# The residual of a cross-attention block: added by VectorE after the product, instead of by TensorE inside it

## What was changed

The product with the identity is gone, and the first chunk's product starts the accumulation. VectorE adds `x_bo` to the PSUM bank and writes the sum to `x2n` in SBUF. The second norm reads its statistics from `x2n` and normalises it from there. ScalarE's two copies of the residual are gone. The semaphore `x2n_done` is now raised by VectorE's addition.

```diff
@@ project(t), TensorE
                     scores_read(pe, 2 * NT - 1)
-                    pe.wait_ge(xbo_done, 1)
-                nc.tensor.matmul(ps[:, PV_BANKS[t], 0:D], ident, x_bo[:, t, :], start=True, stop=False)
                 for c in range(NC):
...
                     mm = nc.tensor.matmul(ps[:, PV_BANKS[t], 0:D], pt[:, c, t * P:(t + 1) * P],
-                                          vw[:, c * P:(c + 1) * P], start=False, stop=c == NC - 1)
+                                          vw[:, c * P:(c + 1) * P], start=c == 0, stop=c == NC - 1)
@@ ScalarE
-            def residual(t):
-
-                act.wait_ge(xn2_done, t + 1)
-                nc.scalar.activation(x2n[:, t, :], ps[:, PV_BANKS[t], 0:D], ACT.Copy).then_inc(x2n_done, 1)
-
...
             read_x2(0)
-            residual(0)
...
                     read_x2(1)
-                    residual(1)
@@ VectorE
             def residual_rows(t):
-                return ps[:, PV_BANKS[t], 0:D]
+                return x2n[:, t, :]
...
             def second_norm_statistics(t):
                 dve.wait_ge(pv_done, t + 1)
+                dve.wait_ge(xbo_done, 1)
+                nc.vector.tensor_tensor(x2n[:, t, :], ps[:, PV_BANKS[t], 0:D], x_bo[:, t, :],
+                                        ALU.add).then_inc(x2n_done, 1)
+                dve.wait_ge(x2n_done, t + 1)
                 statistics_of(residual_rows, (t,), ln2, ln2_step, 2 * t, var2_done)
```

## The program it belongs to

```python
# x: (4, 512, 128), context: (4, 77, 128), 16 heads of 64, 8 experts of 512, top 2
a = _layernorm(x)                                   # mean 0, variance 1, eps 1e-5
q, k, v = a @ Wq.T, context @ Wk.T, context @ Wv.T  # per head
attn = softmax(q k^T * 64 ** -0.5)
x = x + (attn v) @ Wo.T + bo                        # the residual that is moved
n = _layernorm(x)
w = softmax over the two largest of (n @ W_router + b_router)
x = x + sum over e of w[e] * (relu(n @ W1[e] + b1[e]) @ W2[e] + b2[e])
```

## The kernel as it stood

| what | value |
|---|---|
| median of 3 runs | 63.16 us |
| the profiled execution's own time | 63.08 us |
| its span on the slowest core | 61.3 us (the cores: 60.4 to 61.3) |
| TensorE matmul busy | 55.9 us, 91% |
| ScalarE busy | 33.1 us, 54% |
| VectorE busy | 27.6 us, 45% |
| GpSimd busy | 13.0 us, 21% |
| the chain that ended last, by engine | PE 75%, DMA 11%, issue 3%, ACT 3%, DVE 2% |

### One profiled run, no edit

How to read it: one execution, slowest core, us unless ns; L and a number is a source line. 1 busy time by engine, 2 the same in 40 slices (tenths; PEclk the granted TensorE clock), 3 DMA queues, 4 the chain that set the end, 5 groups by cost and what they waited for, 6 DMA issues and landing times.

```text
span 61.3 us, 1592 instructions; the slowest of 8 cores (60.4 to 61.3 us)
## 1 busy us (share of the span) xinstructions
PE 55.9 (91%) x474; PEld 53.3 (87%) x474; DVE 27.6 (45%) x72; ACT 33.1 (54%) x84; POOL 13.0 (21%) x19
## 2 busy tenths in 40 slices
PE   2997978999999799999999999999999999999930
PEld 3995967979999599999989989999889999999920
DVE  0002306738999999732249688200660303030440
ACT  3600201542964989068499698997335666665000
POOL 3000300004007523430064717358000000000000
PEclk9999999999999999999999999999999999999999
DMA  0199898979989998600000000000000000000011
GB/s 0 40 350 195 150 313 288 321 248 355 363 240 366 374 264 310 262 21 16 0 0 0 0 0 11 0 0 0 0 0 0 0 0 11 0 5 0 0 43 43
DMA packets 2167, 7.04 MB, mean 115 GB/s; under 512 B 240, under 2 KB 496, under 8 KB 2160
## 3 DMA queue, kind: packets, MB, share of 16 engines
q1 hardware_dynamic: 2160, 6.95, 37.0%
HBM read 6.82 MB, written 0.13 MB: 113 GB/s over the span
## 4 chain that ended last, share of the span: by engine, by line
PE 75%; DMA 11%; issue 3%; ACT 3%; DVE 2%; SPq 1%; DVEq 0%; ACTq 0%
PE ps L503 20%; DMA front<-in_front 11%; PE ps L430 8%; PE ps L302 7%; PE ps L304 6%; PE ps L303 6%; PE ps L482 5%; PE ps L330 5%; PE ps L405 4%; PE ps L518 3%; PE ps L364 3%; PE ps L439 2%; ACT h L669 2%; PE ps L318 1%; PE ps L309 1%
## 5 line engine op out<-in xcount | busy, mean ns | idle before, releaser
L669 ACT ACTIVATE h<-ps,front 128x256 f32<-128x256 f32 (+1 forms) x40 | 16.3, 432 | 8.5 <-PE ps L304 6.9
L503 PE MATMUL ps<-w_raw,h 128*128 128x128 f32 x112 | 17.7, 275 | 0.1
L503 PEld LDWEIGHTS ps<-w_raw,h 128*128 128x128 f32 x112 | 15.1, 190 | 0.3 <-issue 0.3
L875 DVE SCALAR_TENSOR_TENSOR acc<-ps,rw,acc 128x128 f32<-128x128 f32 x16 | 4.8, 345 | 10.8 <-PE ps L503 10.0
L302 PE MATMUL ps<-x_hi,w_hi 128*128 128x256 f32 x24 | 8.8, 365 | 0.0
L909 POOL TENSOR_TENSOR w_lo<-w_raw,w_hi 128x512 fp32r<-128x512 f32 x5 | 6.4, 1272 | 4.6 <-ACT w_hi L580 4.6
L309 PE MATMUL ps<-const-float32-0.0 128*128 128x128 f32 x34 | 6.2, 352 | 1.1 <-PEq L932 1.1
L309 PEld LDWEIGHTS ps<-const-float32-0.0 128*128 128x128 f32 x34 | 5.9, 266 | 1.1 <-issue 1.1
L304 PE MATMUL ps<-x_hi,w_lo 128*128 128x256 f32 x24 | 6.8, 282 | 0.0
L303 PE MATMUL ps<-x_lo,w_hi 128*128 128x256 f32 x24 | 6.7, 280 | 0.0
L482 PE MATMUL ps<-x,w_raw 128*128 128x128 f32 x32 | 5.6, 286 | 0.2
(11 more groups left out here) (84 smaller groups left out, 81.6 us busy)
## 6 DMA issues: line engine op xcount, KB each, us to landing
w_raw<-in_w_ffn SPq DMA_DIRECT2D x8, 512.0 KB, 15.2
front<-in_front SPq DMA_DIRECT2D x5, 512.0 KB, 8.9
out_n<-acc SPq DMA_DIRECT2D x2, 64.0 KB, 1.5
```

The lines of the kernel that those rows point to most:

```text
L503: mm = nc.tensor.matmul(ps[:, bank, t * P:(t + 1) * P], h32[:, r, t * P - c0:(t + 1) * P - c0], w_raw[:, e, FF + k * P:FF + (k + 1) * P], ...
L669: nc.scalar.activation(h32[:, j % RING, 0:c1 - c0], ps[:, UP_BANKS[j % len(UP_BANKS)], 0:c1 - c0], ACT.Relu, bias=b1_v[:, u:u + 1]).then_i ...
L875: nc.vector.scalar_tensor_tensor(acc[:, t, :], ps[:, bank, t * P:(t + 1) * P], rw[:, t, e:e + 1], acc[:, t, :], ALU.mult, ALU.add).then_in ...
```

## A guess before measuring

TensorE (91% busy) was taken as the bound, with the chain setting the pace at up(0): +0.40 - 0.07 - 0.12 = +0.2 us, less about 0.1 for slack. The 0.1 us shift stays to the end: 63.25 us, range 62.9 to 63.65.

## On the chip

Change in run time: +3.1%.

The kernel became slower: 65.78 us median (64.79 to 70.06) against 63.33 us (63.08 to 66.53) of the kernel before, measured with it. The ratio is 1.0313, with a 95% interval of 1.0189 to 1.0436: slower is clear, slower by over 2% is not. The medians are over all four runs of each kernel, the ratio compares the fast runs alone (64.79 and 65.51 us against 63.08, 63.16 and 63.50 us). The profiled execution took 64.79 us, its slowest core 63.2 us. The forecast was 63.25 us in 62.9 to 63.65.

What follows compares the result with a forecast made beforehand.

Steps and rivals of the forecast that it cites:

- That price: Normalisation reading SBUF: 0.34 us where it took 0.41 us from PSUM, giving back 0.07 us.
- The addition's price in the chain: One VectorE addition with its wait in each tile's chain, priced by the statistics at 0.40 us.
- its cover: At tile 1, a chain 0.33 us longer was expected to be covered by queued expert products ahead of its turn.
- What TensorE and ScalarE were relieved of: One identity product per tile, about 0.2 us of TensorE (0.12 counted at tile 0); two ScalarE copies TensorE never needed.

## Looking back

### Why the prediction was wrong

The forecast was 63.25 us, no change that can be felt; the changed kernel took 65.78 us, and the ratio to the time before is 1.031. Most times below are counted from an event common to all cores, each one's first weight load of the turned probabilities (21.46 us before, 21.51 us after, on the slowest core); from there the last sum ended at 37.99 us before and at 39.54 us after. The turn is TensorE's transposition of a normed tile, and up(0) the first expert product.

**The main cause: the normalisation of tile 1 was held up by GpSimd, because it now reads SBUF.** It took 1.21 us where it took 0.41, and TensorE stood 0.99 us ahead of the turn that needs it. The forecast had priced it at 0.34 us, from the first norm's rows at 9.8 us, and booked 0.07 us as won. But those rows are from a stretch in which GpSimd did nothing beside it (it stood idle from 7.76 to 14.66 us); at tile 1 GpSimd starts its 1.27 us subtraction of expert 2's weights 0.14 us ahead of the normalisation. That price, for a normalisation with GpSimd beside it, is the step that failed first. With the sum written back to PSUM and read from there, and the addition kept, it took 0.41 us beside the same GpSimd instruction, and the last sum ended 0.70 us earlier (38.84 us). With GpSimd's instruction cut in two it took 0.67 us, and ended 0.08 us behind the first half as it had ended 0.08 us behind the whole; the last sum ended 0.53 us earlier. With GpSimd started only after the normalisation, this took 0.34 us and the turn came 0.86 us earlier, though GpSimd then held up later work of VectorE and the last sum ended no earlier (39.62 us). So of the 1.55 us that each core lost behind the common event, 0.86 us are this.

The Trainium skill, "SBUF — State Buffer", section "Who interferes with whom", says that VectorE and GpSimd share one pair of ports to SBUF, that a `tensor_scalar` in a 2-port mode needs it, and an operation with two inputs in SBUF as well beside a GpSimd instruction that reads SBUF, and that whichever issues second is fully blocked for the other's instruction. The traces agree: 1.21 us from SBUF, ending 0.08 us behind GpSimd, and 0.41 us from PSUM beside the same GpSimd instruction. They show no mode as such.

The trace of the kernel before had the warning: VectorE's own subtraction of weights took 1.35 us there, directly behind, beside the same instruction of GpSimd, and 0.68 us in the changed kernel, where GpSimd had ended. The wait was there before, on work that nobody was waiting for. The change put a normalisation on the critical chain in its place.

**The addition's price in the chain was right, its cover was not.** The forecast put the addition with its wait at 0.40 us; it took 0.40. It had up(0) 0.1 us late; it was 0.12. It then had tile 1's chain 0.33 us longer and hidden behind queued expert products. It was 0.52 us longer and only partly hidden. With GpSimd started later, and so out of the way (common event at 21.36 us), the tile was ready at 32.62 - 21.36 = 11.26 us, against 32.20 - 21.46 = 10.74 before: 0.40 us of addition, less 0.07 in the normalisation, and 0.19 us because VectorE could start on tile 1's product only at 8.88 us (30.24 - 21.36), where it was 8.69 (30.15 - 21.46). The turn then came 11.49 - 11.15 = 0.34 us late instead of 0.1. Of these, TensorE itself was 0.13 us late, as the forecast had it: the expert load just ahead of the turn stood at 11.06 us (32.42 - 21.36) for 10.93 (32.39 - 21.46). The other 0.21 us were not covered: before, the turn had followed the tile by 0.41 us, and 0.20 of that is the bare hand-over, as tile 0 shows (tile ready at 28.04 us, its turn loaded at 28.24), so only 0.21 us were slack.

**A term was missing: 0.36 us at the very end.** The change gives VectorE six more recorded instructions, 190 for 184 with its waits counted (two additions and four waits), and the last sum then starts 0.41 us after its last wait instead of 0.04. Taking six needless waits out of the changed kernel took the gap away (end at 39.19 us instead of 39.54), and putting six into the kernel before made it there (38.36 us instead of 37.99). Nothing in the forecast counted instructions.

Together: 0.86 for the held normalisation, 0.34 for the addition, 0.36 at the end are 1.56 us, against 1.55 measured on the cores. With the sum kept in PSUM and six waits taken out the last sum ended at 38.48 us, 0.49 us behind the kernel before: there the addition is all that is left. The ratio of 1.0313 would be 1.98 us; its interval reaches down to 1.2 us, so the device time neither needs more nor rules it out. Some more does lie behind the last sum: from its end to the core's last instruction it was 1.90 to 1.99 us before and 1.93 to 2.20 us in the changed kernel's profiled run.

**What TensorE and ScalarE were relieved of was worth little,** as forecast: of TensorE's 0.2 us at tile 0 the forecast counted 0.12, and VectorE began on the product 0.08 us earlier (4.45 us for 4.53). What ScalarE's two copies were worth no run shows by itself; the forecast had them at nothing.

### What to carry to other kernels

Before an operand of VectorE is moved from PSUM to SBUF, look at what GpSimd does in the same microsecond: a saving of 0.07 us became a wait of 0.86 us. A price must be read from a row whose neighbours are the same, and a row that is twice as long as its work is worth elsewhere (1.35 for 0.68 us) names a contention that a change can move onto the critical chain. Shifting the other engine's instruction was no cure here, since it then met the next work; cutting it in two brought the end 0.53 us forward, and an operand left in PSUM 0.70 us.

### What the runs showed of the hardware

- The wait between VectorE and GpSimd goes both ways. With GpSimd started later, its two subtractions, 1.27 us each alone, took 2.80 us together, while VectorE's rounding took 0.85 us for 0.29 and its subtraction 1.30 for 0.43.
- A last sum behind six more instructions, of whatever kind, came 0.37 us later in the changed kernel, in three variants of it (GpSimd later, sum in PSUM, GpSimd's subtraction in two halves) and in the kernel before with six waits more; with 184 recorded VectorE instructions in place of 190 it never did. It is always the 188th recorded one. What the engine does in that gap the traces don't show.
- A fetch of instructions moves with that gap. In the five kernels with 190 every core fetches a packet of 8 KB on queue q14 that starts 0.28 to 0.61 us after the last sum has ended; in the three with 184 this packet starts 3.65 us or more after it, when the core has ended, and so the page counts 3 packets for 4. The packet starts behind the late sum, so the gap is no wait for this packet itself. The Trainium skill, "Runtime: NRT & Kernel Launch", section "Instruction fetch mechanics", says that an engine's instructions come in blocks of 256 and that crossing from one to the next is mostly hidden. The timing fits a crossing at that sum; no run here shows that the 0.37 us are its cost.
- Where this packet takes long, the output is late. With 184 instructions the last sum's end lies 1.89 to 1.99 us ahead of the core's last instruction on all 24 cores. With 190 it is 1.93 to 2.32 us where the packet took under 0.85 us (27 cores) and 2.61 to 3.17 us where it took 1.13 to 1.98 us (13 cores). Which of the two slows the other is not shown. It can move a device time by more than the 0.37 us.
